# Sixteen-head attentions of a two-layer decoder in groups of four heads, with a transposed score product in place of probability transposes

### What is the reference?

```python
# layer 0 (x is normalised before)
q = (x @ wq.T).reshape(B, S, num_heads, D)      # num_heads 16, D 16
k = (x @ wk.T).reshape(B, S, num_heads, D)
v = (x @ wv.T).reshape(B, S, num_heads, D)
scores = jnp.einsum('bqhd,bkhd->bhqk', q, k) * scale
probs = jax.nn.softmax(scores, axis=-1)
out = jnp.einsum('bhqk,bkhd->bqhd', probs, v).reshape(B, S, H)
return out @ wo.T
# layer 1: the same with biases on q, k and v; keys whose mask is 0 get a score
# of -1e20 before the scaling (setup_inputs gives a mask of ones)
```

### What was edited?

Heads are taken in groups of four, the even or the odd heads of one half of the features, one from each strip of 32 partitions, and each of four PSUM banks holds one head. The scores of two strips are issued in turn. VectorE takes the negated row maxima of the four heads into a spare column of each strip (`nmp`), TensorE turns them, VectorE adds the result to the queries (`QA`): the neighbour's rows of the strip, zero in the queries, carry the negated maximum, against a row of ones in the keys. A second product with keys and queries swapped then gives scores less maximum, transposed, in the same four banks; ScalarE takes the exponentials from there into SBUF, two banks to a signal. No probabilities are transposed or copied. The sums of a row come from a column of ones beside the values, so ScalarE no longer accumulates. The mask of the second layer is read with the maximum, and enters the exponential as a bias per partition. The loop has 26 steps; the work between heads is spread over them anew, and the expert's two weight loads have separate semaphores. The diff, cut to its core:

```diff
+NQ = HM // 4
+VW = HD + 1
+STEPS = 26
+        hs_ps = bank[0:4]
+        ring0 = ([probs[i][:] for i in range(2)] + [probsT[i][:] for i in range(2)]
+                 + [OT[:, 2 * i:2 * i + 2, :] for i in range(4)])
+        ring1 = [w1[:, i, :, 0:S] for i in range(8)]
+        junk = [probs[0], probs[1], probsT[0], probsT[1]]
+        QA = [probs[2][:, 0, :], probs[2][:, 1, :]]
-        UP_AT = (0, 1, 3, 4)
-        DOWN_AT = (11, 13)
+        UP_AT = (1, 3, 5, 7)
+        DOWN_AT = (17, 20)
+        SCORE_AT = (0, 4, 9, 14)
+        TURN_AT = (2, 6, 11, 16)
+        SCORET_AT = (4, 9, 14, 19)
+        SUM_AT = (8, 13, 18, 23)
+        BACK_AT = (11, 16, 21, 25)
...
 # ScalarE
+                if i in SCORET_AT:
+                    q = SCORET_AT.index(i)
+                    for p in range(2):
+                        a.wait_ge(m_scoreT, 2 * H.quad(b, q) + (p + 1))
+                        apart(a)
+                        exp_pair(q, p).then_inc(m_exp, 1)
+                if i in SUM_AT:
+                    q = SUM_AT.index(i)
+                    copy_half(H.work, b, H.sum_at(q), H.OTq[:, q % 2, :])
...
+                def exp_pair(q, p):
+                    for g in (2 * p, 2 * p + 1):
+                        ins = a.activation(ring0[4 * (q % 2) + g], hs_ps[g][:], ACT.Exp)
+                    return ins
...
 # TensorE
+            def score(H, b, q, p):
+
+                if q == 1:
+                    pe.wait_ge(m_max, 2 * H.quad(b, 0) + (p + 1))
+                if q >= 2:
+                    pe.wait_ge(m_exp, 2 * H.quad(b, q - 2) + (p + 1))
+                j, e = q // 2, q % 2
+                for t in range(T2):
+                    for g in (2 * p, 2 * p + 1):
+                        r0 = 32 * g
+                        ins = mm(hs_ps[g][:, t, :], H.Q[e][r0:r0 + 32, j, t * P:(t + 1) * P], H.K[e][r0:r0 + 32, j, :], 0, 1)
+                ins.then_inc(m_score, 1)
+
+            def turn_max(H, b, q):
+
+                pe.wait_ge(m_max, 2 * H.quad(b, q) + 2)
+                W, i = H.work, H.turn_at(q)
+                W.free(pe, b, i)
+                for t in range(T2):
+                    ins = pe.transpose(W.ps(i)[:, 0, t * P:(t + 1) * P], nmp[q % 2][:, t, :], ident[:])
+                W.fill(ins, i)
+
+            def scoreT(H, b, q, p):
+
+                pe.wait_ge(m_max, 2 * H.quad(b, min(q + 1, NQ - 1)) + (p + 1))
+                if p == 0:
+                    H.work.out(pe, b, H.turn_at(q))
+                j, e = q // 2, q % 2
+                for t in range(T2):
+                    for g in (2 * p, 2 * p + 1):
+                        r0 = 32 * g
+                        ins = mm(hs_ps[g][:, t, :], H.K[e][r0:r0 + 32, j, t * P:(t + 1) * P], QA[q % 2][r0:r0 + 32, :], 0, 1)
+                ins.then_inc(m_scoreT, 1)
+
+            def weighted(H, b, q):
+
+                W, i = H.work, H.sum_at(q)
+                pe.wait_ge(m_exp, 2 * H.quad(b, q) + 2)
+                W.free(pe, b, i)
+                for m in range(T2):
+                    for g in range(4):
+                        h = 8 * (q // 2) + 2 * g + q % 2
+                        ins = mm(W.ps(i)[32 * g:32 * g + 32, 0, :], VmP[:, m, h * VW:h * VW + 32],
+                                 H.ring[4 * (q % 2) + g][:, m, :], m, T2)
+                W.fill(ins, i)
+
+            def head_steps(H, b, i, values):
+
+                if i in SCORE_AT:
+                    for p in range(2):
+                        score(H, b, SCORE_AT.index(i), p)
+                if i in SCORET_AT:
+                    for p in range(2):
+                        scoreT(H, b, SCORET_AT.index(i), p)
+                if i in TURN_AT:
+                    turn_max(H, b, TURN_AT.index(i))
+                if i in BACK_AT:
+                    turn_back(H, b, BACK_AT.index(i))
+                if i in SUM_AT:
+                    if i == SUM_AT[0]:
+                        values()
+                    weighted(H, b, SUM_AT.index(i))
...
 # VectorE
+            def quad_max(q, p, one):
+
+                spare = HD * (1 - q % 2)
+                for g in (2 * p, 2 * p + 1):
+                    ins = one(g, nmp[q % 2][:, :, 32 * g + spare:32 * g + spare + 1])
+                ins.then_inc(m_max, 1)
...
+                if i in TURN_AT:
+                    q = TURN_AT.index(i)
+                    k = H.turn_at(q)
+                    W.full(v, b, k)
+                    ins = v.tensor_tensor(QA[q % 2], W.ps(k)[:, 0, :], H.Q[q % 2][:, q // 2, :], ALU.add)
+                    W.copy(ins, k)
```

More of the change, by code:

```diff
@@ L246, in build @@
         consts = sem("consts")
+        POOL_CONSTS = 14
+        CONSTS = POOL_CONSTS + 11
+        v_ones = sem("v_ones")
         cv = sem("cv")
@@ L354, in build, with __init__, quad, turn_at @@
         (ATTN0, X1T, XATT, N1T, QM, KM, VM) = range(8, 15)
-        HEADS0 = 15
-        WA = Work(W_BANK, w_filled, w_copied, (12, 11), (0, 0))
+        WA = Work(W_BANK, w_filled, w_copied, (12, 15), (0, 0))
+        class Heads:
+            def __init__(self, work, turn0, out0, quad0, Q, K, ring, OTq):
+                self.work, self.turn0, self.out0, self.quad0 = work, turn0, out0, quad0
+                self.Q, self.K, self.ring, self.OTq = Q, K, ring, OTq
+            def quad(self, b, q):
+                return NQ * b + (self.quad0 + q)
+            def turn_at(self, q):
+                return self.turn0 + 2 * q
+            def sum_at(self, q):
+                return self.out0 + 4 * q
+            def back_at(self, q):
+                return self.out0 + 4 * q + 2
         CTXW = 5
@@ L577, in _ @@
             g.iota(pidx[:], [[1, 1]], base=0, channel_multiplier=1, **big).then_inc(consts, 1)
-            g.wait_ge(const_in, 16 * 11)
+            for e in range(2):
+                g.memset(nmp[e][:], 0.0).then_inc(consts, 1)
+            g.wait_ge(const_in, 16 * 12)
             g.tensor_copy(lens[:], lens_i[:]).then_inc(len_ok, 1)
@@ L795, in layer0 @@
                 WA.full(a, b, QM)
-                WA.copy(a.activation(QTm[:], WA.ps(QM)[:], ACT.Copy, scale=1.0 / SQM), QM)
+                a.activation(QTe[:], WA.ps(QM)[:], ACT.Copy, scale=evens[:, 0:1])
+                WA.copy(a.activation(QTo[:], WA.ps(QM)[:], ACT.Copy, scale=odds[:, 0:1]), QM)
                 WA.full(a, b, KM)
[L798 to L808, removed]
+                a.activation(KTe[:], WA.ps(KM)[:], ACT.Identity, bias=ind[0][:, 0:1], scale=even[:, 0:1])
+                WA.copy(a.activation(KTo[:], WA.ps(KM)[:], ACT.Identity, bias=ind[1][:, 0:1], scale=odd[:, 0:1]), KM)
+                def exp_pair(q, p):
+                    for g in (2 * p, 2 * p + 1):
+                        ins = a.activation(ring0[4 * (q % 2) + g], hs_ps[g][:], ACT.Exp)
+                    return ins
+                for i in range(STEPS):
+                    head_steps(HA, b, i, exp_pair)
+                    if not last and i == 1:
                         copy_f(b + 1, 4)
-                    if not last and k == 1:
+                    if not last and i == 3:
                         copy_w(FA(b + 1), b + 1, CTXW, cW[:])
-            a.wait_ge(consts, 14)
+            a.wait_ge(consts, CONSTS)
             layer0(0, True, False)
@@ L873, in keys, with queries @@
                 for t in range(D2):
-                    a.activation(kFe[:, t, :], FC.ps(K1)[:, t, :], ACT.Identity, bias=bke[:, t:t + 1],
+                    a.activation(KTe[:, t, :], FC.ps(K1)[:, t, :], ACT.Identity, bias=bke[:, t:t + 1],
                                  scale=even[:, 0:1])
-                    ins = a.activation(kFo[:, t, :], FC.ps(K1)[:, t, :], ACT.Identity, bias=bko[:, t:t + 1],
+                    ins = a.activation(KTo[:, t, :], FC.ps(K1)[:, t, :], ACT.Identity, bias=bko[:, t:t + 1],
                                        scale=odd[:, 0:1])
                 FC.copy(ins, K1)
+            def queries(b):
+                FC.full(a, b, Q1)
+                for t in range(D2):
+                    a.activation(QTe[:, t, :], FC.ps(Q1)[:, t, :], ACT.Identity, bias=bqe[:, t:t + 1],
+                                 scale=evens[:, 0:1])
+                    ins = a.activation(QTo[:, t, :], FC.ps(Q1)[:, t, :], ACT.Identity, bias=bqo[:, t:t + 1],
+                                       scale=odds[:, 0:1])
+                FC.copy(ins, Q1)
             def between(b, i, begin, end, expert):
@@ L910, in body @@
-            def body(b, begin, heads, end, expert):
[L911 to L914, removed]
+                if end and i == 1:
+                    copy_w(FC, b, O1T, oT)
+                if begin and i == 5:
+                    FC.full(a, b, X3T)
+                    for t in range(D2):
+                        ins = a.activation(x3T[:, t, :], FC.ps(X3T)[:, t, :], ACT.Copy, scale=bvec[:, t:t + 1])
+                    FC.copy(ins, X3T)
@@ new lines, in between @@
+                if end and i == 12:
+                    FC.full(a, b, X5T)
+                    for t in range(D2):
```

(185 more changed lines are left out.)

243 lines of the change are left out of this document (91 added, 152 removed).

### What does the profiler show before the change?

How to read it: one execution, slowest core, us unless ns; L and a number is a source line. 1 busy time by engine, 2 the same in 40 slices (tenths; PEclk the granted TensorE clock), 3 DMA queues, 4 the chain that set the end, 5 groups by cost and what they waited for, 6 DMA issues and landing times. The chain is left out here.

```text
span 1683.5 us, 24024 instructions
## 1 busy us (share of the span) xinstructions
PE 1459.4 (87%) x7200; PEld 1028.0 (61%) x7201; DVE 753.9 (45%) x2333; ACT 609.6 (36%) x1932; POOL 200.7 (12%) x268
## 2 busy tenths in 40 slices
PE   7798887979879798886955999997899999999986
PEld 6667565666756667564633555554566777777764
DVE  2254453634536354362441111112567666666541
ACT  4253442524435244350311222221345444445431
POOL 1102102010110201101011000001311122111000
PEclk9899998999989999897557999998689999999998
DMA  4002011010101001010011111111112102210111
GB/s 160 13 7 70 7 44 31 21 48 6 50 25 44 25 6 62 6 44 13 1 58 55 41 41 41 40 42 52 38 29 82 64 25 88 84 47 25 60 60 66
DMA packets 37218, 72.36 MB, mean 43 GB/s; under 512 B 6834, under 2 KB 22066, under 8 KB 34866
## 3 DMA queue, kind: packets, MB, share of 16 engines
q1 hardware_dynamic: 33714, 62.33, 11.1%
q0 software_dynamic: 3456, 9.44, 1.7%
HBM read 57.07 MB, written 14.68 MB: 43 GB/s over the span
## 5 line engine op out<-in xcount | busy, mean ns | idle before, releaser
L710 ACT ACTIVATE s_probs<-bank,s_nmax 128x256 f32<-128x256 f32 x384 | 178.5, 470 | 200.6 <-DVE s_nmax L1354 200.5
L984 PE MATMUL bank<-s_ident,s_probs 128*128 128x128 f32 x1312 | 219.6, 294 | 21.5 <-ACT s_probs L710 11.1
L710 ACT ACTIVATE s_probs<-s_probs,s_nmax 128x256 f32<-128x256 f32 x272 | 136.0, 501 | 244.5 <-DVE s_nmax L1361 244.5
L984 PEld LDWEIGHTS bank<-s_ident,s_probs 128*128 128x128 f32 x1312 | 147.7, 146 | 120.2 <-issue 71.7
L1354 DVE TENSOR_REDUCE s_nmax<-bank 128x2 f32<-128x512 f32 x192 | 132.5, 690 | 159.3 <-PE bank L935 159.3
L1361 DVE CUSTOM_DVE_ANT_0 s_probs<-bank,s_mask 128x256 f32<-128x256 f32 x272 | 104.4, 421 | 154.5 <-PE bank L935 105.2
L935 PE MATMUL bank<-s_w,s_tT 128*128 x320 | 150.5, 614 | 13.1 <-issue 12.3
L935 PE MATMUL bank<-s_KTo,s_QTm 32*128 32x256 f32 x512 | 153.4, 421 | 2.0 <-DVE s_nmax L1361 2.0
L935 PE MATMUL bank<-s_KTe,s_QTm 32*128 32x256 f32 x512 | 153.0, 420 | 2.1 <-ACT s_QTm L907 1.0
L935 PEld LDWEIGHTS bank<-s_KTo,s_QTm 32*128 32x128 f32 x512 | 90.4, 196 | 47.9 <-issue 32.1
L935 PEld LDWEIGHTS bank<-s_KTe,s_QTm 32*128 32x128 f32 x512 | 89.6, 194 | 43.1 <-issue 25.3
(11 more groups left out here) (241 smaller groups left out, 2226.9 us busy)
## 6 DMA issues: line engine op xcount, KB each, us to landing
s_w<-in_w SPq DMA_DIRECT2D x24, 512.0 KB, 4.4
s_QT<-in_W SPq DMA_DIRECT2D x7, 1024.0 KB, 4.8
s_OT<-in_W SPq DMA_DIRECT2D x7, 1024.0 KB, 6.7
s_x<-rows_by_expert SPq DMA_DIRECT2D x40, 128.0 KB, 2.0
expert_out<-s_nT SPq DMA_DIRECT2D x40, 128.0 KB, 1.7
s_cT<-in_cT SPq DMA_DIRECT2D x16, 256.0 KB, 2.6
s_xT<-in_xT SPq DMA_DIRECT2D x8, 256.0 KB, 2.6
s_x<-in_x SPq DMA_DIRECT2D x8, 256.0 KB, 2.9
```

Source lines behind the costliest of these rows:

```text
L710: ins = a.activation(dst[:, t, :], src[:, t, :], ACT.Exp, bias=bias[:, t:t + 1], scale=scale, accum_out=acc(t))
L984: ins = pe.transpose(pt_ps[k % 2][:, m, t * P:(t + 1) * P], src[:, t, m * P:(m + 1) * P], ident[:])
```

### What were the times without the change?

| | before |
|---|---|
| median of 3 runs | 1683.68 us (1683.16 to 1684.22) |
| span of the profiled execution | 1683.5 us |
| TensorE matmul | 1459.4 us busy (87%), 7200 records |
| TensorE weight load | 1028.0 us (61%) |
| VectorE | 753.9 us (45%) |
| ScalarE | 609.6 us (36%) |
| GpSimd | 200.7 us (12%) |

### Did it help?

The edit cost 1.9% of the run time.

The kernel with the change takes 1716.47 us (1710.12 to 1718.36, four runs) against 1683.95 us before it (1683.16 to 1684.40, four runs): a ratio of 1.0188, 95% interval 1.0168 to 1.0207. The change made the kernel 1.9% slower; 1638 us had been forecast.

The account below looks back on a forecast made before the run. TensorE was taken to set the time; its work per four heads falls from 7.79 to about 6.0 us, less new waits. Gains of 14 us in the first layer and about 30 in the second gave 1638 us, range 1575 to 1695.

Parts of the forecast that it names:

- TensorE bounds both layers: Head stages: TensorE sets the time, without a gap in the first layer, busy 52.42 of 53 us in the second.
- strips of 32 rows overlap: Score products: matmuls on two row strips run at once in half the time, 2.1 us for each product of four heads.
- The waits: Shared banks: transposed scores wait 0.6 and 0.35 us for maxima; the weighted sum comes 0.7 us after the other work.
- 7.65 forecast: First layer, where little else fills the waits: 7.65 us per four heads, with TensorE's work about 6.0 us.
- the price in the sum: TensorE's work per four heads: 2.1 + 2.1 + 0.35 + 1.07 + 0.35, about 6.0 us, down from 7.79.
- 35.8 forecast: First layer, with start and tail: 35.8 instead of 37.5 us a batch, 14 us gained in eight.
- The gain forecast for the second layer: Second layer: the wait for exponentials is filled, the other stays; 3.5 to 4 us a batch gained, about 30 in eight.
- four times 1.79 less 0.95: Second-layer batch: four times (7.79 - 6.0) - 0.95, some delay by norms on VectorE taken, given as 3.5 to 4 us.
- The rival it named, strips that don't overlap: Both layers: each product costs 4.2 us, 64 groups dearer by 2.4 to 3, near 1850 us; chance of slower 0.16.

### Why was the prediction wrong?

The main cause: the change takes work off TensorE and puts waits in its place, with these waits TensorE's granted clock falls to half again and again, and the work that is left runs in part at half speed. Before the change TensorE was busy for 35.28 of the 37.40 us of a 16-head attention in the first layer, at clock 1.00. After it was busy for 31.54 of 41.19 us at a mean clock of 0.74. Filling the waits with matmuls of no use, four of 0.48 us for four heads at most, with nothing else altered but the order of two waits, brought the kernel from 1716.5 to 1615.8 us, and time at half clock from 526 to 230 us (263 in the kernel before the change, which takes 1684.0). The 16-head attention of the first layer then took 34.62 us at clock 1.00. Leaving half of the keys out of the row maximum, which shortens the waits and adds nothing to TensorE, brought 1607.8 us and 370 us at half clock.

Point by point:

- That TensorE bounds both layers was right: 56.42 of 57.00 us busy in a batch of the second layer before.
- That strips of 32 rows overlap was right, and its size was too small. The forecast took 2.1 us for a product of four heads; measured were 1.16 us for eight matmuls on four strips, where two matmuls on one strip took 1.13. That is 4 x 1.13 / 1.16 = 3.9 times the rate, not twice. It didn't matter in which order the strips were issued: with the two matmuls of a strip put side by side the product took 1.17 us and the kernel 1721.1 us. The Trainium skill (TensorEngine Tiling (Array Packing), Key Properties) says that tiles work independently and can load weights and multiply in parallel; the trace agrees, with these 1.16 us.
- The waits were named rightly and mis-sized, as the products ended sooner than thought: 1.51 us before a transposed product where 0.6 was forecast, 0.92 instead of 0.7 before a weighted sum. The transposed product itself took 2.25 us with the wait before its second half, where 2.1 and 0.35 had been forecast. VectorE's maxima of four heads take 2.49 us, more than twice a product. The two errors nearly cancelled: while the clock was still full, from 407.3 us on, a product, its waits, the transposed product and the small transposes led to the weighted sums 6.2 us later (413.50); with 1.07 us for these that is about 7.3 us for four heads, 7.65 forecast, 7.79 before. So at full clock four heads of the first layer would have gained no less than was forecast.
- The step that failed is the price in the sum: every matmul and every product was taken at the full clock of the stretch they were read from. There the clock was 1.00 with TensorE busy for 35.28 of 37.40 us. The forecast itself left TensorE idle for 1.65 of 7.65 us and didn't ask what that does to the clock. At half clock four heads took 10.41 us (415.37 to 425.78). With the useless matmuls and the clock at 1.00 the attention took 34.62 us, against 35.8 forecast and 37.40 before: there the rest of the sum held.
- The gain forecast for the second layer, 3.5 to 4 us a batch, turned into a loss of 1 us for the same reason: 57.96 us at clock 0.88, against 57.00 at 1.00. There the longest wait was 2.80 us: VectorE began the maxima only after the norm work of other batches. The forecast's own terms, four times 1.79 less 0.95, give 3.4 us, so 3.5 to 4 was a little high too. With the useless matmuls a batch took 54.0 us at clock 0.97 (1401.9 to 1455.9), where the same steps took 56.7 before (1336.5 to 1393.1).
- The rival it named, strips that don't overlap, near 1850 us, didn't come. The slowdown came another way.

The Trainium skill (TensorE: Matmul & The Clock Gate, "A second HAM failure mode: psum-queue depth-cycling") tells of a kernel that cycles through PSUM banks, idles briefly between groups of matmuls, and swings between both clocks. The trace agrees: four banks in turn, waits of 0.6 to 1.7 us, and in one 16-head attention (614.58 to 655.77 us) a clock of 1.00 from 622 to 624 us, 0.50 from 626 to 630 and 1.00 again from 632 to 634.

The last batch of the first layer shows the change with the low clock on both sides. No other work is interleaved there, and the kernel before already ran at half clock for most of its 16-head attention. From its first score product to the first instruction behind it, it took 55.22 us, and the kernel with the change 43.28 us, also mostly at half clock (windows of the kernel before, then of the kernel with the change):

```profile
802.49:857.71 55.22, 51.80 (x201) 30.84 (x200) 24.49 (x45) 17.73 (x68) 0.00 (x0) 0.60 0.00 0
```

```profile
831.79:875.07 43.28, 31.27 (x209) 17.57 (x208) 14.59 (x33) 10.11 (x20) 0.00 (x0) 0.55 0.00 1
```

Where both kernels have the low clock, the change is 12 us faster. It loses where it had the low clock and the kernel before did not.

The same batch also limits the account. In the kernel before, the clock fell near 807 us, after a wait of 0.97 us that ended at 805.45. It then stayed at half for more than 40 us, although TensorE had no gap at all; an earlier batch ran the same instructions, as densely, at full clock:

```profile
808.00:850.00 42.00, 42.00 (x148) 24.63 (x146) 17.69 (x31) 13.36 (x52) 0.00 (x0) 0.50 0.00 1
396.00:420.00 24.00, 24.00 (x155) 15.21 (x153) 17.65 (x32) 13.50 (x53) 0.00 (x0) 1.00 0.00 0
```

So filling or shortening the waits brings the clock back, but the waits don't say how long a low clock lasts. Whether the kind of work counts too is open.

What stays open: the share of the rest of the new schedule (26 steps, the expert's weights in two parts) wasn't measured by itself. Nor was it tried what filler costs or gives in the kernel before. What ends a stretch at half clock stays open as well.

### What carries over to other kernels?

Where an engine with a two-level clock bounds a kernel, work taken off it can be worth nothing where waits take its place: here 98 us less of busy TensorE went with 25 us more of span. Price the new waits, then price the remaining work at half clock too, and let the forecast's range hold both. A quick test on the chip is a few useless matmuls into a free part of a PSUM bank ahead of the wait; if the kernel gets faster and its granted clock rises, the clock is the matter, and real work is better moved there (not tried here). The products of four heads on four row strips took 1.16 us where one head's took 1.13, so the next limit was the engine that reads their banks: the maxima took 2.49 us.

### What did the runs show that had not been expected?

- The clock fell with short waits only: in the 16-head attention from 614.58 to 655.77 us none was over 1.7 us, and the mean clock there was 0.74; in the one from 401.3 us on, waits of 0.78, 1.51 and 0.92 us stood around the fall at 412.7.
- A low clock also outlasted the waits: 42 us at half clock with TensorE busy all the time, in the kernel before.
- With both kernels mostly at half clock the change gained 12 us in a 16-head attention (43.28 against 55.22 us); at full clock, with useless matmuls in the waits, 2.8 us (34.62 against 37.40).
- Adding 123 us of useless matmul work made the kernel 78 us faster; adding 84 us of it (176 matmuls), 101 us faster.
- Matmuls of different row strips overlap in both orders that were tried within a product: 1.16 us with strips in turn, 1.17 with the two of a strip side by side.
- Before the change too the clock cost time: 263 us of 1683.5 were at half clock.
